# The second attention of an eight-stage kernel, rebuilt with eight heads at a time and scores laid with the keys on the partitions

## The diff under test

The second layer's attention gets a function of its own. It works in 64 beats, a beat is eight heads of one sequence. Scores are made twice: once with the queries on the partitions, as one fp32r product of the high parts, for the maxima alone; and once with the keys on the partitions ("turned"), in three fp32r products plus one that adds the negated maxima by a row of ones. The 32 rows of a group of four heads stand in their own strip of 32 rows of the array, and neighbouring products use different strips. One exponential of 1024 columns writes fp32 probabilities that are already turned, and they are multiplied in native fp32 with values of 9 columns. The values of all sequences and heads are projected once before the loop, and DMAs instead of GpSimd lay out the masked keys and queries. The other seven parts keep their work.

```diff
+def mixed_head_attention(nc, c, d):
+    MIX, DV = 4, 8
+    PAIRS = P // DV
+    VW = DV + 1
+    G = KC
+    STEPS = G * B
+    BEATS = 2 * STEPS
+    AHEAD, PV_LAG, SUM_LAG, TURN_LAG, OUT_LAG = 3, 2, 4, 5, 6
+    SCALE = DV ** -0.5
...
+        m_rows = sb("m_rows", [P, 2, HALF], F32R)
...
+        qm = sb("qm", [P, QUERIES, 2, MIX, P], F32R)
+        km = sb("km", [P, KEYS, MIX, P], F32R)
+        prob = sb("prob", [P, 3, 2, HALF])
...
+        v_aug = sb("v_aug", [P, B, G * PAIRS, VW])
...
+        S, ST, OB, TB, OUT, PJ = c.bank[0:2], c.bank[2:4], c.bank[4], c.bank[5], c.bank[6], c.bank[7]
+        S_PAIR, ST_PAIR = c.psum[:, 0:2, :], c.psum[:, 2:4, :]
+        EARLY = c.bank[4:8]
...
+        early = ["fb", "wv0", "wv1", "wv2", "wv3", "wk", "wq", "k0", "k1", "v0", "q0", "v1", "q1"] + [f"v{b}" for b in range(2, B)]
+        WITH_NORM = {1: ["fb", "wv0"], 2: ["wv1"], 3: ["wv2"], 4: ["wv3"], 5: ["wk"], 6: ["wq"]}
+        AFTER_NORM = early[7:]
...
+        PASS_AT = {0: "wq", 1: "wk", 2: "q0", 3: "q0", 4: "q0", 5: "k0", 6: "k0", 7: "k0",
+                   10: "q1", 11: "q1", 12: "q1", 13: "k1", 14: "k1", 15: "k1"}
...
+            def lay_keys(T):
+                g, b = divmod(T, B)
+                sp.wait_ge(*high_taken(g, f"k{b // HB}"))
+                sp.wait_ge(masks_set, 1)
+                if T >= KEYS:
+                    sp.wait_ge(s_full, 4 * (T - KEYS + 1))
+                for m in range(MIX):
+                    sp.dma_start(fp(km[m::MIX, T % KEYS, m, :]), fp(kn[m::MIX, 0, tokens(b)])).then_inc(keys_landed[T % KEYS], 16)
+            def lay_queries(T):
+                g, b = divmod(T, B)
+                sp.wait_ge(*taken(g, f"q{b // HB}"))
+                sp.wait_ge(masks_set, 2)
+                if T >= QUERIES:
+                    sp.wait_ge(st_full, 4 * (T - QUERIES + 1))
+                for m in range(MIX):
+                    sp.dma_start(fp(qm[m::MIX, T % QUERIES, :, m, :]), fp(qn[m::MIX, :, tokens(b)])).then_inc(queries_landed[T % QUERIES], 16)
...
+            def project(name, bank, ks, done):
+                w, rhs = (wq, xnT) if name[0] == "q" else (wk, c.ctxT)
+                for k in ks:
+                    ins = split_passes(nc, bank[:, :], [x[:, k, :] for x in w], [x[:, k, halved(name)] for x in rhs], k == 0, k == KC - 1)
+                if k == KC - 1:
+                    ins.then_inc(done, 1)
...
+                elif name[0] == "v":
+                    b = int(name[1])
+                    if b == 0:
+                        pe.wait_ge(early_free, early_tile("wv3") + 1)
+                    for k in range(KC):
+                        ins = split_passes(nc, bank[:, :], [x[:, k, tokens(b)] for x in c.ctxT], [x[:, k, :] for x in wv], k == 0, k == KC - 1)
+                    ins.then_inc(early_full, 1)
...
+            def scores(h):
+                T, j = divmod(h, 2)
+                b = T % B
+                if j == 0:
+                    pe.wait_ge(keys_landed[T % KEYS], 64 * (T // KEYS + 1))
+                if h:
+                    pe.wait_ge(max_ready, h)
+                else:
+                    pe.wait_ge(norm.low, B)
+                for u in range(2):
+                    rows = slice(32 * (2 * j + u), 32 * (2 * j + u + 1))
+                    nc.tensor.matmul(S[u][:, :].rearrange("p (m t) -> p m t", m=MIX), qn[rows, 0, tokens(b)], km[rows, T % KEYS, :, :],
+                                     start=True, stop=True).then_inc(s_full, 1)
+            def turned_scores(h):
+                T, j = divmod(h, 2)
+                b = T % B
+                if h:
+                    pe.wait_ge(p_ready, h)
+                if j == 0:
+                    pe.wait_ge(queries_landed[T % QUERIES], 64 * (T // QUERIES + 1))
+                for n, (x, y) in enumerate(PASSES):
+                    for u in range(2):
+                        rows = slice(32 * (2 * j + u), 32 * (2 * j + u + 1))
+                        nc.tensor.matmul(ST[u][:, :].rearrange("p (m t) -> p m t", m=MIX), kn[rows, x, tokens(b)],
+                                         qm[rows, T % QUERIES, y, :, :], start=n == 0, stop=False)
+                if j == 0:
+                    pe.wait_ge(m_ready, T + 1)
+                if h == 0:
+                    pe.wait_ge(rows_set, 1)
+                for u in range(2):
+                    rows = slice(32 * (2 * j + u), 32 * (2 * j + u + 1))
+                    nc.tensor.matmul(ST[u][:, :], ones_row[rows, :], m_rows[rows, T % 2, :], start=False, stop=True).then_inc(st_full, 1)
+            def values(h):
+                T, j = divmod(h, 2)
+                g, b = divmod(T, B)
+                pe.wait_ge(p_ready, h + 1)
+                if j == 0 and T:
+                    pe.wait_ge(o_ready, T)
+                if j == 0 and g == 0:
+                    pe.wait_ge(early_free, early_tile(f"v{b}") + 1)
+                    pe.wait_ge(values_set, 1)
+                for u in range(2):
+                    for m in range(MIX):
+                        head = (2 * j + u) * MIX + m
+                        out = OB[:, head * VW:(head + 1) * VW]
+                        ins = nc.tensor.matmul(out, prob[:, h % 3, u, m * P:(m + 1) * P], v_aug[:, b, g * PAIRS + head, :],
+                                               start=True, stop=True)
+                ins.then_inc(pv_done, 1)
...
+            norm.on_tensor(pe, lambda b: [early_work(x) for x in WITH_NORM.get(b, [])])
+            for name in AFTER_NORM:
+                early_work(name)
+            for beat in range(-AHEAD, BEATS + OUT_LAG + 1):
+                if 0 <= beat < BEATS:
+                    turned_scores(beat)
+                if 0 <= beat - PV_LAG < BEATS:
+                    values(beat - PV_LAG)
+                if 0 <= beat + AHEAD < BEATS:
+                    scores(beat + AHEAD)
+                if beat % 2:
+                    T = (beat + 1) // 2
+                    if 0 <= T < STEPS:
+                        pe.wait_ge(max_ready, 2 * T + 2)
+                        if T == 0:
+                            pe.wait_ge(early_free, len(early))
+                        before = (beat - 1 - OUT_LAG) // 2 + 1
+                        if before > 0:
+                            pe.wait_ge(x_added, before)
+                        if T:
+                            pe.wait_ge(m_ready, T)
+                        nc.tensor.transpose(OUT[:, 0:P], minus_max[:, T % 2, :], c.ident).then_inc(turned_max, 1)
+                    T = (beat - TURN_LAG) // 2
+                    if 0 <= T < STEPS:
+                        pe.wait_ge(o_ready, T + 1)
+                        if T:
+                            pe.wait_ge(oT_low, T)
+                        nc.tensor.transpose(TB[:, 0:P], o_sb[:, T % 2, :], c.ident).then_inc(o_turned, 1)
+                else:
+                    T = (beat - OUT_LAG) // 2
+                    if 0 <= T < STEPS:
+                        g = T // B
+                        pe.wait_ge(oT_low, T + 1)
+                        pe.wait_ge(m_ready, min(beat // 2 + 1, STEPS))
+                        if T:
+                            pe.wait_ge(x_added, T)
+                        if T % B == 0:
+                            pe.wait_ge(wo_split, g + 1)
+                        split_passes(nc, OUT[:, :], [x[:, T % 2, :] for x in oT], [x[:, g % 2, :] for x in wo], True, True).then_inc(out_full, 1)
...
+                    nc.scalar.activation(prob[:, beat % 3, :, :], ST_PAIR, ACT.Exp).then_inc(p_ready, 1)
...
+                    sums = OB[:, 0:PAIRS * VW].rearrange("p (h w) -> p h w", w=VW)
+                    nc.vector.reciprocal(o_inv[:, r, :].unsqueeze(2), sums[:, :, DV:VW]).then_inc(o_step, 1)
+                    dve.wait_ge(o_step, T + 1)
+                    if T >= 2:
+                        dve.wait_ge(o_turned, T - 1)
+                    nc.vector.tensor_tensor(o_sb[:, r, :].rearrange("p (h e) -> p h e", e=DV), sums[:, :, 0:DV],
+                                            o_inv[:, r, :].unsqueeze(2).broadcast_to([P, PAIRS, DV]), ALU.mult).then_inc(o_ready, 1)
+                n = beat + AHEAD
+                if 0 <= n < BEATS:
+                    dve.wait_ge(s_full, 2 * n + 2)
+                    T, j = divmod(n, 2)
+                    if j == 0 and T >= 2:
+                        dve.wait_ge(turned_max, T - 1)
+                    out = minus_max[:, T % 2, :].rearrange("p (s n) -> p s n", n=32)[:, 2 * j:2 * j + 2, 0:MIX]
+                    nc.vector.tensor_reduce(out, S_PAIR.rearrange("p u (m t) -> p u m t", m=MIX), AX.X, ALU.max, negate=True).then_inc(max_ready, 1)
...
+                        nc.vector.tensor_tensor(m_rows[:, T % 2, :].rearrange("p (m t) -> p m t", m=MIX),
+                                                OUT[:, 0:P].unsqueeze(1).broadcast_to([P, MIX, P]),
+                                                c.consts[:, MASKR:MASKR + MIX].unsqueeze(2).broadcast_to([P, MIX, P]), ALU.mult).then_inc(m_ready, 1)
...
```

(28 more changed lines are left out.)

301 lines of the change are left out of this document (added).

## The program it belongs to

```python
# H = 16 groups, M = 4, dk = 8; b = 8 sequences of s = 128 tokens, dm = 512
def proj(x, W, bias):
    y = (x @ W.T + bias).reshape(b, s, H, dk, M)
    return jnp.transpose(y, (0, 2, 1, 3, 4))
qh = proj(layernorm(x), Wq, bq)
kh, vh = proj(ctx, Wk, bk), proj(ctx, Wv, bv)
def interfere(x):
    return x + 0.1 * amp[0] * jnp.einsum('bhsdi,hij->bhsdj', x, interference)
qh, kh, vh = (interfere(qh), interfere(kh), interfere(vh))
scores = jnp.einsum('bhqdm,bhkdm->bhqkm', qh, kh) / math.sqrt(dk)
weights = jax.nn.softmax(scores, axis=3)
out = jnp.einsum('bhqkm,bhkdm->bhqdm', weights, vh)
out = jnp.transpose(out, (0, 2, 1, 3, 4)).reshape(b, s, dm)
x = x + out @ Wo.T + bo
```

## Where the time went without the edit

| | before |
|---|---|
| median of three runs | 1716.35 us |
| profiled execution | 1715.65 us, span 1713.9 us, mean granted clock 0.946 |
| TensorE products busy | 1496.6 us (87%), 9626 records |
| VectorE busy | 1067.4 us (62%) |
| ScalarE busy | 859.8 us (50%) |
| GpSimd busy | 692.0 us (40%) |
| second attention, first instruction of its set-up on VectorE | 283.7 us |
| its output additions to x, 32 | first starts at 343.1 us, last at 660.9 us |

### One profiled run, no edit

How to read it: one execution, slowest core, us unless ns; L and a number is a source line. 1 busy time by engine, 2 the same in 40 slices (tenths; PEclk the granted TensorE clock), 3 DMA queues, 4 the chain that set the end, 5 groups by cost and what they waited for, 6 DMA issues and landing times. The chain is left out here.

```text
span 1713.9 us, 28207 instructions
## 1 busy us (share of the span) xinstructions
PE 1496.6 (87%) x9626; PEld 1245.1 (73%) x9626; DVE 1067.4 (62%) x2141; ACT 859.8 (50%) x2808; POOL 692.0 (40%) x697
## 2 busy tenths in 40 slices
PE   5888787889898986877999888999999999999966
PEld 5766666778787865666777677878788787878755
DVE  6788875686868686466666646364645455554654
ACT  5666622676767673025454245464545545363531
POOL 2211040734444424044444257373736465554520
PEclk9999988999999996967999989999999999999997
DMA  3000011000000001013323011010001010101001
GB/s 133 13 14 7 1 44 48 9 19 8 20 7 2 2 1 44 17 43 108 110 73 110 0 64 38 25 37 24 37 24 61 0 61 0 61 12 49 1 13 50
DMA packets 18002, 59.60 MB, mean 35 GB/s; under 512 B 3072, under 2 KB 3328, under 8 KB 15616
## 3 DMA queue, kind: packets, MB, share of 16 engines
q1 hardware_dynamic: 17920, 58.52, 10.3%
HBM read 56.41 MB, written 2.10 MB: 34 GB/s over the span
## 5 line engine op out<-in xcount | busy, mean ns | idle before, releaser
L727 ACT ACTIVATE a_prob<-bank,a_minus_max 128x128 f32<-128x128 f32 x768 | 220.9, 380 | 65.1 <-DVE a_minus_max L839 63.9
L839 DVE TENSOR_REDUCE a_minus_max<-bank 128x4 f32<-128x512 f32 x192 | 130.6, 680 | 69.1 <-PE bank L49 69.0
L1797 ACT ACTIVATE a_prob<-a_prob,a_minus_max 128x128 f32<-128x128 f32 x256 | 99.8, 391 | 123.7 <-DVE a_minus_max L1868 123.1
L49 PE MATMUL bank<-a_wo_hi,a_oT_hi 128*128 128x512 f32 x320 | 136.5, 426 | 25.9 <-DVE a_oT_lo L1874 18.1
L855 DVE TENSOR_TENSOR a_pT_lo<-bank,a_pT_hi 128x512 f16<-128x512 f32 x192 | 131.3, 684 | 25.5 <-ACT a_pT_hi L723 24.9
L723 ACT CAST a_pT_hi<-bank 128x512 f16<-128x512 f32 x192 | 114.3, 595 | 39.9 <-PE bank L620 39.4
L49 PE MATMUL bank<-a_wo_hi,a_oT_lo 128*128 128x512 f32 x320 | 127.6, 399 | 0.0
L49 PE MATMUL bank<-a_wo_lo,a_oT_hi 128*128 128x512 f32 x320 | 127.3, 398 | 0.0
L620 PE MATMUL bank<-consts_sb,a_prob 128*128 128x128 f32 x768 | 115.7, 273 | 0.0
L620 PEld LDWEIGHTS bank<-consts_sb,a_prob 128*128 128x128 f32 x768 | 96.3, 141 | 25.9 <-issue 0.4
L1874 DVE TENSOR_TENSOR a_oT_lo<-bank,a_oT_hi 128x512 fp32r<-128x512 f32 x64 | 44.2, 691 | 102.6 <-ACT a_oT_hi L1803 102.6
(11 more groups left out here) (296 smaller groups left out, 4810.4 us busy)
## 6 DMA issues: line engine op xcount, KB each, us to landing
f_packed<-in_L_packed SPq DMA_DIRECT2D x11, 768.0 KB, 4.8
a_raw<-in_L_wq SPq DMA_DIRECT2D x8, 1024.0 KB, 4.8
a_raw<-in_L_wo SPq DMA_DIRECT2D x8, 1024.0 KB, 4.7
f_scales<-in_L_s SPq DMA_DIRECT2D x22, 256.0 KB, 5.4
a_raw<-in_L_wkv SPq DMA_DIRECT2D x8, 512.0 KB, 3.2
a_w_nat<-in_L_wqkv SPq DMA_DIRECT2D x4, 768.0 KB, 4.9
f_scales<-in_L_s SPq DMA_DIRECT2D x44, 64.0 KB, 4.6
x<-in_x SPq DMA_DIRECT2D x2, 1024.0 KB, 6.6
```

What stands on the lines that cost most here:

```text
L49: ins = nc.tensor.matmul(out, stationary[s], moving[m], start=first and n == 0, stop=last and n == 2)
L727: ins = nc.scalar.activation(prob[:, n % 4, h * P:(h + 1) * P], S[n % 2][:, h * P:(h + 1) * P], ACT.Exp, bias=minus_max[:, n % 4, h:h + 1])
L839: nc.vector.tensor_reduce(minus_max[:, n % 4, :], scores, AX.X, ALU.max, negate=True).then_inc(max_ready, 1)
L1797: ins = nc.scalar.activation(prob[:, n % 3, h, :], prob[:, n % 3, h, :], ACT.Exp, bias=minus_max[:, n % 3, h:h + 1], accum_out=sums[:, n % ...
```

## Measured

The edit cost 13.1% of the run time.

The changed kernel takes 1938.57 us (four runs, 1929.81 to 1944.88), against 1713.3 us before, measured beside it: 1.131 times as long (95% interval 1.1245 to 1.137).

A forecast was written before the change was run, and what follows sets the result against it. TensorE was taken to bound the second attention: 5.33 us a beat, less 1.15 shared, plus 0.3 handovers, gives 4.5; 64 beats are 288 us, 58 less. With 22 us more ahead, net 36 saved: 1681 us, range 1645 to 1732.

The forecast's parts named there:

- TensorE sets the pace of the stage: Second attention: the matrix engine is the limit, busy 73.42 of 80 us; VectorE needs only about 2.8 us a beat.
- Every slot priced at full clock: New loop's products at old slots: 0.23 us per 512 columns, 0.11 per native fp32 record; 5.33 us a beat unshared.
- 1.76 forecast: Value products in a beat of the second attention: sixteen native fp32 records were to take 1.76 us.
- Neighbouring products in different 32-row strips share a slot: Score products of the second attention: if two share a slot, 1.15 us go and the beat is 4.2 us.
- 0.3 us for handovers, a beat of 4.5 us: New loop: 0.3 us for handovers on top of 4.2 us makes 4.5 us a beat, 288 us for 64 beats.
- 0.81 us of projections: Projections inside the new loop: 48 products at 0.23 and 16 at 0.12 us in 16 beats, 0.81 us a beat.
- 22 us more ahead of the loop: Before the first beat: ten more tiles of twelve products, 27.6 us, less 5.3 us of the old first value half.
- The way to the other side: Second attention: no shared slots, beat 5.6 us, loop 360 us, kernel about 1753 us; chance of slower 0.20.

## Review

### Why the prediction was wrong

The change made the kernel 225 us slower, 1938.57 us in place of 1713.3, where 36 us of gain were forecast. The main cause is TensorE's clock. In the loop of the second attention it was granted 0.99 before and 0.54 after, and a beat (eight heads of one sequence) took 8.14 us in place of the 5.3 us of the two items that it replaces: 176 us over the loop. Waiting is not what grew: by the profile's rows TensorE was idle for 20 of the loop's 525 us, against 35 of 338 us before. It was busy for 96% of the loop, most of it at half speed.

That it is the clock was shown by making the same products fuller. With up to 126 in place of 9 columns streamed past each loaded block of probabilities the kernel fell to 1799.57 us, with a clock of 0.84 in the loop. With the score products over all 128 rows, and narrow values again, it took 1847.3 us at a clock of 0.81. With both, the clock stayed at 0.99, the kernel took 1780.22 us and a beat 5.81 us. So at least (8.14 - 5.81) x 63 = 147 us of the loss go with the clock, and both kinds of product share in it. In the kernel with both edits the score products no longer share slots; where two runs can be compared at full clock, over the same eight beats, that costs 0.41 us a beat (5.76 against 5.35 us). An estimate for the changed kernel's beat at full clock is then 5.81 - 0.41 = 5.4 us, and for the cost of the clock (8.14 - 5.4) x 63 = 173 us.

The steps of the prediction in turn:

- *TensorE sets the pace of the stage.* Right: it was busy for 303 of the old loop's 338 us and for 505 of the new one's 525, where VectorE and ScalarE were busy for 29% and 16%.
- *Every slot priced at full clock (0.23 us for 512 columns, 0.11 us for each of the two records that a native fp32 product leaves in the trace).* This is the step that failed. The slots were read where 128-row, 512-column products filled the array, and the clock was carried over to a loop that had fewer of them. The prediction never asked what the new mix of products would do to it. In the new loop's mix the clock was 0.54: sixteen value records took 3.55 us at the lower level, against 1.95 us in a stretch at full clock (1.76 forecast), and a 512-column slot 0.43 us in place of 0.23. This moved the beat from about 5.4 to 8.14 us.
- *Neighbouring products in different 32-row strips share a slot, which saves 1.15 us a beat.* They do share, and this was named as the great uncertainty, but it saved less. Under full clock six turned-score products in strips took 0.80 us from the first start to the next kind of product, and 1.55 us over all 128 rows. The Trainium skill, "TensorE: Matmul & The Clock Gate", Part 3, states that products in distinct row groups run at the same time; the trace agrees, with 0.27 us a pair against 0.26 us a single one. Over whole beats at full clock the four pairs of score products that could be compared saved 0.41 us and not 0.92. And the sharing came with a lower clock: with fp16 values the kernel took 1722.25 us with strips and 1688.37 us without them, though it then had four more slots a beat.
- *0.3 us for handovers, a beat of 4.5 us.* Mis-sized even without the clock: with wide values, from 600 to 650 us at a clock of 1.00, a beat took 5.4 us. TensorE was idle for 8% of that stretch (45.97 of 50 us busy), 0.4 us a beat. The rest is in the value block (2.0 us) and at each change of kind: the four pairs of turned scores took 1.1 us where four slots were counted as 0.92 us, and the pair of plain scores 0.43 us where one slot of 0.23 us was counted. The other way, the sum charged 0.81 us of projections to all 64 beats, and the last 16 have none: 13 us too much.
- *22 us more ahead of the loop, for ten more tiles of projection products.* The tiles cost that: twelve took 33.6 us (312.65 to 346.27 us), where those before took 12.5 us (296.55 to 309.07 us). But the first exponential started 42.3 us later. Another 5 us passed between the last tile and the first exponential (7.6 us in place of 2.5 us), and 7.6 us in the set-up ahead of the tiles. The last 8.5 us lie ahead of the stage, in code that was not changed: the last product of the part before started at 284.52 in place of 275.99 us. In the five other changed kernels, with that same code, it started between 278.2 and 284.9 us, and why it moves stays open.
- *The way to the other side: no shared slots, a beat of 5.6 us, 1753 us.* The wrong danger: with the clock up and the score slots unshared the beat was 5.81 us, near that sum. It was the clock, and it cost more than the whole range allowed for.

At full clock throughout, the changed kernel would be at about 1938.57 - 173, some 1765 us (an estimate from the two beats; 1792 us by the lower bound of 147 us): its beat of 5.4 us has no advantage over the old pair's 5.3, and the longer start stays. So the forecast gain was missing for a second, smaller reason, the under-counted beat and start.

### What to carry to other kernels

Slots on TensorE may be added up only if the new loop keeps the clock at which they were read. So before summing, look at what replaces the full products of the old loop: here nine-column products behind full weight loads, and pairs of products over 32 rows, took the clock and with it half the speed of TensorE's other products. Read the granted clock of the stage first when a change there goes wrong: that TensorE is busy for 96% says nothing about its speed. And a probe is cheap: stream more columns past the same weights, and if the kernel gets faster, as here from 1938.57 to 1799.57 us, look at the clock.

### What the runs showed of the hardware

- More streamed columns made the kernel faster: from 9 to up to 126 columns a value product, same loads, 1938.57 to 1799.57 us. Sixteen native fp32 records of 9 columns took 1.95 us at full clock, 0.12 us each, and sixteen of 126 columns 2.05 us, 0.13 us each, so the columns were nearly free.
- A busy TensorE can be at 1.2 GHz for nearly a whole stage: 504.79 of 525 us busy at 0.54. The Trainium skill, "TensorE: Matmul & The Clock Gate", Part 1, describes a gate that follows how busy the engine has recently been. Busy as the profile's rows count it does not decide here: 96% busy had 0.54, and 88% busy (261.08 of 295 us) had 0.93, with 128-row score products.
- 32-row products in pairs finish two products in a slot (six in 0.80 us, against 1.55 us over 128 rows) and yet hold the clock down: with fp16 values the loop's clock was 0.61 with strips and 0.93 without.
- What in the 32-row products lowers it stays open: the rows that stand idle, the two products at once, the shorter time that they take beside the value block, or the switches between 32-row and 128-row products. Before the turned scores the weight loads paused for 34.9 us in all over the changed loop, and before the value blocks for 36.0 us, with nothing in the profile that they waited for. No run separates these.
